# Where expert weights are loaded, and where the attention output is projected, in a Perceiver layer on one core

### What is the reference?

```python
# x: (1,128,256); context: (1,12544,256); all float32
def xattn(x, context):                       # 16 heads of 64
    q, k, v = x @ Wq, context @ Wk, context @ Wv
    attn = softmax(q @ k.T * 64 ** -0.5)     # over all 12544 context rows
    return (attn @ v) @ Wo
def linear_attn(x):                          # 16 heads of 16, features of 128
    q, k, v = split(x @ W_qkv.T)
    qp, kp = elu(q @ proj) + 1, elu(k @ proj) + 1
    return (qp @ (kp.T @ v) / (qp @ kp.sum())) @ W_out.T + b_out
def experts(x):                              # top 1 of 16, at most 10 tokens each
    combine, dispatch = route(x @ gate_w.T)
    return combine @ (gelu((dispatch @ x) @ w1) @ w2)   # w1: 256x1024, w2: 1024x256 for each expert
x = x + xattn(layernorm(x), ctx)
x = x + linear_attn(layernorm(x))
x = x + experts(layernorm(x))
```

### Which lines change?

- There are 20 places for expert weights instead of 17. The attention and gate weights (`tail_w`) no longer have a buffer of their own; they go into the buffers of the context chunk, loaded between the turns of the last chunk. One more unit is prefetched in the second chunk, and the place under `tail_w` and one in `Vall` are used too.
- ScalarE issues no weight loads any more. SyncE issues nine of them behind the last turn, and the next ones as buffers come free.
- `Oacc` is laid out so that the contexts of a pair of heads are contiguous, and it is divided in place. Division, transposes and the product with `Wo` go in four groups: pairs 0 to 3, 4 and 5, 6, 7. The first three groups are done ahead of or around the weighing of the last pairs.
- Of the transposes of the attention weights, the last two (and their copies by ScalarE) move behind the product with `Wo`.

```diff
-PREFETCHED = 3
+PREFETCHED = 4
...
-        Oacc = sb("Oacc", [P, H, VW])
+        Oacc = sb("Oacc", [P, HP, 2 * VW])
+        O = [Oacc[:, j, 1:1 + P] for j in range(HP)]
...
-        ARENA = 22016
+        ARENA = 22528
...
-        tail_w = sb("tail_w", [P, 9 * D])
+        tail_w = late_mem[:, raw_at:raw_at + 9 * D]
...
+        TAIL_SLOT = -(-raw_at // UNIT)
+        unit += [late_mem[:, n * UNIT:(n + 1) * UNIT] for n in range(LATE_UNITS) if n != TAIL_SLOT]
...
+        unit += [Vf[:, 0:UNIT], late_mem[:, TAIL_SLOT * UNIT:(TAIL_SLOT + 1) * UNIT]]
         unit += [Wo_sb[:, :, :].rearrange("p j d -> p (j d)"), bd[:, :, :].rearrange("p k n -> p (k n)"),
                  Pf[:, 0:UNIT], WT[:, :]]
...
+        TAIL_BANK = (4, 5, 6, 0, 1)
+        O_GROUPS = ((0, 4), (4, HP - 2), (HP - 2, HP - 1), (HP - 1, HP))
...
+                    if i == NC - 1 and k < 5:
+                        load_tail(k)
 
             sp.wait_ge(s_ready, T_ALL)
-            for n in range(EARLY_UNITS, KEY_UNITS):
-                load_unit(sp, PREFETCHED + n)
-            for n in range(KEY_UNITS, EXP_UNITS):
-                load_unit(sp, PREFETCHED + n)
+            sp.wait_ge(wT_ps, 3)
+            for n in range(PREFETCHED, PREFETCHED + EXP_UNITS - 1):
+                load_unit(sp, n)
             sp.wait_ge(pv_done, T_ALL)
-            for n in range(EXP_UNITS, LATE_UNITS):
-                load_unit(sp, PREFETCHED + n)
+            for n in range(PREFETCHED + EXP_UNITS - 1, PREFETCHED + LATE_UNITS):
+                load_unit(sp, n)
+            sp.wait_ge(wT_ps, 5)
+            load_unit(sp, PREFETCHED + LATE_UNITS)
...
                     if last and k == HP - KEYS_AHEAD:
-                        act.wait_ge(lo_done, NC * PER_CHUNK)
-                        for n in range(EARLY_UNITS):
-                            load_unit(act, PREFETCHED + n)
+                        for n in range(3):
+                            take_tail(n)
...
-            for n in range(2):
+            for n, (j0, j1) in enumerate(O_GROUPS):
                 act.wait_ge(OT_ps, n + 1)
-                nc.scalar.copy(OT[:, 4 * n:4 * n + 4, :].rearrange("p j l -> p (j l)"), bk(n)).then_inc(OT_ready, 1)
+                nc.scalar.copy(OT_all[:, j0 * P:j1 * P], bk(4 + j0 // 4)[:, j0 % 4 * P:(j0 % 4 + j1 - j0) * P]
+                               ).then_inc(OT_ready, 1)
+            for n in (3, 4):
+                take_tail(n)
             root(1)
...
-            dve_.wait_ge(summed, T_ALL)
-            link(v.reciprocal(den, Oacc[:, :, DH]))
-            for n in range(2):
...
+            def normalise(n):
+                j0, j1 = O_GROUPS[n]
+                dve_.wait_ge(summed, T_ALL - HP + j1)
+                link(v.reciprocal(den[:, j0:j1, :], Oacc[:, j0:j1, 0:P + 2:P + 1]))
+                for e in range(2):
+                    values = Oacc[:, j0:j1, 1 + e * DH:1 + (e + 1) * DH]
+                    ins = v.tensor_tensor(values, values, den[:, j0:j1, e].unsqueeze(2).broadcast_to([P, j1 - j0, DH]),
+                                          ALU.mult)
+                ins.then_inc(O_ready, 1)
+
+            normalise(0)
+            normalise(1)
+            add_values(NC - 1, HP - 2, 1)
+            normalise(2)
+            add_values(NC - 1, HP - 1, 1)
+            normalise(3)
...
+            pe.wait_ge(wT_ready, 3)
+            pe.wait_ge(s_rest, 16 * (2 + H))
+            turn_O(0)
+            turn_O(1)
+            weigh(NC - 1, HP - 2)
+            project_O(0)
+            project_O(1)
+            turn_O(2)
+            project_O(2)
+            weigh(NC - 1, HP - 1)
+            turn_O(3)
+            project_O(3)
+            turn_tail(3)
+            turn_tail(4)
             pe.wait_ge(wT_ready, 5)
...
```

More of the change, by code:

```diff
@@ L111, in perceiver_layer @@
         Wv_part = [split_w[:, 1, s] for s in range(2)]
+        raw_at = place[0]
         raw = part(CT * D).rearrange("p (j k) -> p j k", j=CT)
@@ L123, in perceiver_layer @@
         PT = [[PT_all[:, (2 * b + s) * 2 * ROWS:(2 * b + s + 1) * 2 * ROWS] for s in range(2)] for b in range(2)]
+        part(UNIT // 4)
         assert place[0] == ARENA
@@ L127, in perceiver_layer @@
         Wk_sb, Wq_sb, Wv_sb = [early[:, n * UNIT:(n + 1) * UNIT].rearrange("p (k n) -> p k n", k=KH) for n in range(3)]
-        tail_w = sb("tail_w", [P, 9 * D])
+        assert 9 * D <= CT * D * 2
+        tail_w = late_mem[:, raw_at:raw_at + 9 * D]
         Wqkv_sb = [tail_w[:, r * D:(r + 1) * D] for r in range(6)]
@@ L132, in perceiver_layer @@
         unit = [early[:, n * UNIT:(n + 1) * UNIT] for n in range(PREFETCHED)]
-        unit += [late_mem[:, n * UNIT:(n + 1) * UNIT] for n in range(LATE_UNITS)]
+        TAIL_SLOT = -(-raw_at // UNIT)
+        assert (TAIL_SLOT + 1) * UNIT >= raw_at + 9 * D
+        unit += [late_mem[:, n * UNIT:(n + 1) * UNIT] for n in range(LATE_UNITS) if n != TAIL_SLOT]
         def tiles_of(t):
@@ L189, in perceiver_layer @@
             xn_split = over.enter_context(nc.sbuf_tensor("xn_split", [P, 2, D], F32R))
-        den = Pf[:, 5 * BANK + 8 * NE:5 * BANK + 8 * NE + H]
+        den = sb("den", [P, HP, 2])
         zden = Pf[:, 5 * BANK + 8 * NE + H:5 * BANK + 8 * NE + 3 * H]
-        O = Vf[:, 0:INNER]
-        OT = Vf[:, INNER:2 * INNER].rearrange("p (j l) -> p j l", j=HP)
+        OT_all = qT_all[:, :].bitcast(F32)
+        OT = OT_all.rearrange("p (j l) -> p j l", j=HP)
         free = 2 * INNER
@@ L202, in perceiver_layer @@
         lg = Pf[:, 5 * BANK:5 * BANK + 8 * NE].rearrange("p (r e) -> p r e", r=8)
-        small = Pf[:, 6 * BANK + CS:6 * BANK + CS + 8]
-        oh = Pf[:, 6 * BANK:6 * BANK + CS]
-        of = Oacc[:, :, :].rearrange("p h d -> p (h d)")
+        late = 5 * BANK + 8 * NE + 3 * H
+        oh = Pf[:, late:late + CS]
+        small = Pf[:, late + CS:late + CS + 8]
+        of = Oacc[:, :, :].rearrange("p j d -> p (j d)")
         comb = of[:, 0:NE * CS]
         disp = diag[:, :]
-        dispT = O.rearrange("p (k n) -> p k n", k=KH)
-        combT = Vf[:, INNER:INNER + NE * CS].rearrange("p (q s) -> p q s", q=NQ)
+        dispT = OT_all.rearrange("p (k n) -> p k n", k=KH)
+        combT = Pf[:, late + CS + 8:late + CS + 8 + NE * CS].rearrange("p (q s) -> p q s", q=NQ)
         hh = qp
@@ L383, in _, with load_tail @@
             sp.dma_start(raw, ctx_chunks[1]).then_inc(raw_loaded, 16)
[L384 to L388, removed]
+            def load_tail(k):
+                if k == 0:
+                    sp.wait_ge(ctx_turned[(NC - 1) % 2], 16 * NC)
+                for r in (2 * k, 2 * k + 1):
+                    if r < 6:
+                        sp.dma_start(Wqkv_sb[r], W_qkv[r * P:(r + 1) * P, :]).then_inc(s_tail, 16)
+                    elif r < 8:
+                        sp.dma_start(Wout_sb[r - 6], W_out[(r - 6) * P:(r - 5) * P, :]).then_inc(s_tail, 16)
+                    elif r == 8:
+                        sp.dma_start(gate_sb, gate_w).then_inc(s_tail, 16)
             for i in range(NC):
@@ L475, in block_ @@
                     skip_first(pool, summed, i * HP + (k + 1 - HP))
-                    pair = Oacc[:, 2 * k:2 * k + 2, 0:DH + 1]
+                    pair = Oacc[:, k, 0:2 * (DH + 1)].rearrange("p (h d) -> p h d", h=2)
                     pool.tensor_tensor(pair, pair, alpha[:, hs].unsqueeze(2).broadcast_to([P, 2, DH + 1]),
@@ L574, in block_ @@
                         split_ctx(i + 1)
[L575 to L580, removed]
                     b = k % 2
@@ L588, in block_, with take_tail @@
                     if last and k == HP - KEYS_AHEAD:
-                        act.wait_ge(lo_done, NC * PER_CHUNK)
-                        for n in range(EARLY_UNITS):
-                            load_unit(act, PREFETCHED + n)
+                        for n in range(3):
+                            take_tail(n)
+            def take_tail(n):
+                act.wait_ge(wT_ps, n + 1)
+                nc.scalar.copy(WT[:, n * BANK:(n + 1) * BANK] if n < 4 else gateT[:, :, :].rearrange("p k n -> p (k n)"),
+                               bk(TAIL_BANK[n], BANK if n < 4 else KH * NE)).then_inc(wT_ready, 1)
             act.wait_ge(vone_ready, 1)
@@ L791, in add_values @@
                 got = bk(WEIGHED, 2 * (DH + 1)).rearrange("p (h d) -> p h d", h=2)
[L792 to L795, removed]
+                values, sums = O[k].rearrange("p (h d) -> p h d", h=2), Oacc[:, k, 0:P + 2:P + 1]
+                v.scalar_tensor_tensor(values, got[:, :, 0:DH], value_inv[:, par:par + 1], values, ALU.mult, ALU.add)
+                v.tensor_tensor(sums, sums, got[:, :, DH], ALU.add).then_inc(summed, 1)
             def block_(i, par, before=None, first=False, last=False):
@@ L826, in _ @@
             block_(NC - 1, 1, NC - 2, last=True)
-            for k in range(HP - WEIGH, HP):
-                add_values(NC - 1, k, 1)
-            dve_.wait_ge(summed, T_ALL)
-            link(v.reciprocal(den, Oacc[:, :, DH]))
-            for n in range(2):
```

(34 more changed lines are left out.)

### What does the profiler show before the change?

One profiled execution on the slowest core, in us unless ns is written; L12 is line 12 of the kernel. 1 busy time (PEld: TensorE's weight loads), 2 busy tenths in 40 slices (PEclk: granted clock), 3 DMA queues, 4 the chain that ended last, 5 costly groups with the idle time before them and its releaser, 6 DMA issues.

```text
span 1034.6 us, 24473 instructions
## 1 busy us (share of the span) xinstructions
PE 910.4 (88%) x9246; PEld 512.3 (50%) x9246; DVE 632.4 (61%) x1331; ACT 713.8 (69%) x973; POOL 575.4 (56%) x378
## 2 busy tenths in 40 slices
PE   4699979989999899999999999999999999657685
PEld 3255545555455455545555554555545555346332
DVE  6666646766667666666666666676666767413241
ACT  4687847877787787877868778787878887704131
POOL 3185753946749576674857658485674855510000
PEclk9899989999999999999999999999999999958598
DMA  8089896895968959696885968879596878994197
GB/s 274 19 156 192 175 236 108 152 171 92 217 116 176 149 112 196 110 202 108 157 161 110 211 110 183 138 136 174 104 202 120 157 135 134 209 331 155 41 368 247
DMA packets 497345, 169.14 MB, mean 163 GB/s; under 512 B 460881, under 2 KB 492386, under 8 KB 497250
## 3 DMA queue, kind: packets, MB, share of 16 engines
q1 hardware_dynamic: 495890, 162.45, 76.8%
q10 hardware_dynamic: 1360, 5.24, 1.3%
HBM read 51.92 MB, written 0.13 MB: 50 GB/s over the span
## 4 chain that ended last, share of the span: by engine, by line
PE 30%; issue 18%; DMA 13%; POOL 12%; ACT 9%; SPq 9%; DVE 7%; ACTq 0%; DVEq 0%; POOLq 0%
PE pair L941 30%; DMA late_mem<-Pall 10%; POOL Pall L473 10%; ACT late_mem L550 5%; SPq L373 3%; SPq L378 2%; ACT Vall L516 2%; DMA late_mem<-in_L_ffn_w_dram 1%; DVE pair L780 1%; DVE pair L777 1%; DMA bd<-in_L_ffn_w_dram 1%; SPq L398 1%; SPq L348 1%; SPq L407 1%; SPq L367 1%
## 5 line engine op out<-in xcount | busy, mean ns | idle before, releaser
L473 POOL TENSOR_TENSOR Pall<-late_mem,Pall 128x1792 f16<-128x1792 f32 x112 | 401.9, 3588 | 282.9 <-ACT alpha L586 145.8
L941 PE MATMUL pair<-late_mem 128*128 128x448 f16 (+1 forms) x2520 | 528.6, 366 | 10.1 <-DVE late_mem L720 9.9
L941 PEld LDWEIGHTS pair<-late_mem 128*128 128x128 f16 x2520 | 238.8, 98 | 283.4 <-issue 32.5
L731 DVE SCALAR_TENSOR_TENSOR Vall<-pair,Vall 128x512 f16<-128x512 f32 x196 | 129.0, 687 | 207.9 <-ACT Vall L516 207.9
L550 ACT ACTIVATE late_mem<-pair,negmax,columns 128x896 f32<-128x896 f32 x224 | 233.1, 1095 | 11.5 <-DVE negmax L785 11.5
L511 ACT ACTIVATE late_mem<-pair 128x448 f16<-128x448 f32 x222 | 120.6, 543 | 162.2 <-PE pair L941 160.9
L941 PE MATMUL pair<-Vall,late_mem 128*128 128x65 f16 (+1 forms) x4704 | 164.8, 195 | 52.7 <-DMA late_mem<-Pall 39.2
L941 PEld LDWEIGHTS pair<-Vall,late_mem 128*128 128x128 f16 x4704 | 157.9, 99 | 88.0 <-issue 71.4
L584 ACT CAST Pall<-late_mem 128x1792 f16<-128x1792 f32 x112 | 191.2, 1707 | 0.0
L941 PE MATMUL pair<-late_mem,qT 64*128 64x448 f16 x1344 | 148.2, 354 | 20.2 <-ACT late_mem L550 13.4
L777 DVE TENSOR_REDUCE pair<-pair 128x1 f32<-128x896 f32 x112 | 123.0, 1098 | 60.3 <-PE pair L941 60.2
(11 more groups left out here) (158 smaller groups left out, 403.2 us busy)
## 6 DMA issues: line engine op xcount, KB each, us to landing
late_mem<-in_L_ffn_w_dram SPq DMA_DIRECT2D x15, 1024.0 KB, 11.0
late_mem<-in_ctx_dram SPq DMA_DIRECT2D x14, 896.0 KB, 6.5
early<-in_L_ffn_w_dram SPq DMA_DIRECT2D x6, 1024.0 KB, 6.7
late_mem<-in_L_ffn_w_dram ACTq DMA_DIRECT2D x5, 1024.0 KB, 10.2
late_mem<-Pall SPq DMA_TRANSPOSE x224, 4.2
Wo_sb<-in_L_ffn_w_dram SPq DMA_DIRECT2D x2, 1024.0 KB, 8.2
bd<-in_L_ffn_w_dram SPq DMA_DIRECT2D x2, 1024.0 KB, 7.8
early<-in_L_xattn_Wk_dram SPq DMA_DIRECT2D x1, 1024.0 KB, 7.5
```

Of the source, the lines that this page charges most:

```text
L473: pool.tensor_tensor(P_part[b][1], P32[b], P_part[b][0], ALU.subtract).then_inc(plo_ready, 1)
L731: v.scalar_tensor_tensor(value_at(V_lo, half, j, DH), projected(at), KV_SCALE, value_at(V_hi, half, j, DH), ALU.mult, ALU.subtract).then_i ...
L941: return pe.matmul(out_, lhsT, rhs, start=start, stop=stop, skip_group_check=True)
```

### How long did it take before?

| what | value |
|---|---|
| measured time, median of 3 runs | 1036.11 us (1035.71 to 1037.54) |
| profiled execution, its own time | 1036.36 us |
| its span in the profile | 1034.6 us |
| TensorE busy | 910.4 us (88%) |
| VectorE, ScalarE, GpSimd busy | 632.4, 713.8, 575.4 us |
| HBM read | 51.92 MB |

### What was expected?

The prediction took DMA, at 394 GB/s with the engines full, to bound the experts at the kernel's end. Its terms, 8.5 + 5 - 2 + 7.9 = 19.4 us, took 1036.1 to 1016.7 us, range 1011.5 to 1022.

### What happened to the run time?

The edit saved 1.6% of the run time.

The changed kernel took 1020.58 us, median of 4 runs (1019.26 to 1023.48), against 1036.82 us of the kernel before (median of 4 runs, 1035.71 to 1037.97): a ratio of 0.984, 95% interval 0.9814 to 0.9867. That is 16.2 us less, inside the range forecast and 3.9 us above the likeliest value. The profiled execution took 1021.61 us, with a span of 1019.9 us.

A forecast was written before the change was run, and what follows sets the result against it.

The forecast's parts named there:

- Loads in the way of the turns: End of the pairs: five 1 MB weight loads in ScalarE's queue delay the last turns and last weighing; gain 8.5 us.
- The 1 us allowed for the loads queued directly behind the last turn: End of the pairs: loads queued behind the last turn may slow it; 1 us allowed within the 8.5 us gain.
- The output weights: Last weighing to the sum in x_sb, 10.3 us: with seven of eight head pairs done beforehand, about 5.3 us; gain 5.
- The table load brought to light: Behind the last weighing: two weight transposes and copies ahead of ScalarE's hidden 1.28 us table load expose about 2 us.
- Three loads fewer behind the first used group of expert weights: Experts, bound by DMA: twelve loads instead of fifteen after the first group's use; three at 2.65 us gain 7.9 us.
- The idle DMA: Before 980 us: the five more loads that must land earlier fit into idle DMA; no cost counted.
- The pair loop: Pair loop, about 900 of the 1036 us: keeps its instructions; no change in time counted.

### Why the prediction held, and which terms were off

**Main cause.** The kernel became 16.2 us faster (1036.82 to 1020.58 us) because three stretches near its end shrank. The wait for turns (the DMA transposes of the softmax weights) that weight loads had held up: last scores to last weighing 25.07 to 16.25 us (25.15 to 15.54 in a second trace of each kernel). The work between the last weighing and the first residual sum: 10.31 to 3.95 us (11.71 to 3.94). The wait for the last expert weights: the expert stage 58.29 to 50.49 us (56.58 to 50.08). Undone one at a time, on the same chip as the changed kernel at 1020.88 us, they gave 1027.12 us (four of the loads ahead of the turns again), 1029.52 us (the product with `Wo` behind the last weighing again) and 1029.9 us (17 places again). In the traces each gave back its own stretch, 11.1, 6.1 and 7.0 us; the rest of the three differences comes from other stretches, which also move between runs of the same kernel.

**Loads in the way of the turns: forecast 8.5 us, 8.8 and 9.6 in the two pairs of traces.** The prediction said that five loads in ScalarE's queue hold up the last turns and with them the last weighing. (From its own points, a start at 920.23 instead of 911 and 1 us allowed, the gain is 8.2 us and not 8.5.) With four of the loads back, one turn took 9.08 us to issue, and the last weighing came 11 us later after the last scores than in the changed kernel beside it. The loads stood in ScalarE's queue and the turns in SyncE's. This agrees with the Trainium skill, "DMA: Bandwidth & Descriptors", section "Rules for kernel authors", which says that transfers spread over issuing engines all run on the same 16 DMA engines and interleave. The 1 us allowed for the loads queued directly behind the last turn does not show. In the kernel with the product with `Wo` put back behind the last weighing, the last weighings waited for turns alone: the last one started 4.03 us after its turn was issued (911.25 to 915.28), with the loads queued behind it, and the one before 4.20 us (905.02 to 909.22), with none.

**The output weights: forecast 5 us, measured 6.4 and 7.8 in the two pairs of traces, 6.1 when undone.** The prediction had seven of the eight head pairs multiplied with `Wo` ahead of the last weighing. The sum counted 2.5 us for the last weighing, its length at the lower clock. TensorE had been busy with the early products just ahead of it, its granted clock rose from 0.50 to 1.00 of full speed during them, and the weighing ran at the higher level: 1.42 us. With the products put back behind it, that weighing took 2.46 us and the whole stretch 10.01 us.

**The table load brought to light: forecast 2 us lost, measured 1.1.** Two transposes of attention weights and ScalarE's copies of them were moved behind the product with `Wo`, ahead of a table load of 1.28 us that had been hidden. The direction was right and the size was taken too high: the two copies take 0.59 and 0.19 us, and the table load ends at 921.73, 1.1 us after VectorE's variance was ready at 920.60. With the transposes and copies put ahead, the stretch fell from 2.85 to 1.76 us.

**Three loads fewer behind the first used group of expert weights: forecast 7.9 us, measured 7.8 and 6.5 in the two pairs of traces, 7.0 when undone.** With 17 places in the changed kernel, the expert stage took 57.06 us against 50.08, with DMA full at 384 to 409 GB/s from 985 to 1015 us and the last weights in at 1022.5 us. That DMA sets the end was right; that 7.8 lies so near to 7.9 is luck. From the first load behind the first used group to the last landing, three loads fewer saved 8.8 us (982.86 to 1026.98 before, 975.25 to 1010.57 after). The prediction put the clock of the matmuls at nothing, and it moved the rest: the 58 matmuls behind the last landing took 5.34 us instead of 3.65, at a granted clock of 0.68 of full speed instead of 1.00, and the expert matmuls ahead of that first load came 0.7 us sooner to their end (5.84 us instead of 6.55). In the second trace of the kernel before these took 4.75 us, which is why its stage is 1.7 us shorter.

**The idle DMA was not free: the first step that failed.** The prediction said that the five more units that must land early fit into the idle DMA, and counted nothing for them. They do fit, but they keep DMA full while the linear attention runs, and there a wait of ScalarE grew from 1.60 to 4.18 us, and the stretch from the values to the key sums by 2.0 us. The profile names no engine as the cause of the wait ("issue"). The two lines are of the kernel before and of the changed kernel, each from its timeline:

```profile
947.52 0.63 ACT L615 ACTIVATE Pall<-Pall 128x512 f32<-128x512 f32 x1 [1.60 <-issue]
```

```profile
942.75 0.60 ACT L638 ACTIVATE Pall<-pair 128x512 f32<-128x512 f32 x1 [4.18 <-issue]
```

What the DMA queues did in these waits (packets, MB, share of 16 engines), first 945.5 to 947.6 us of the kernel before, then 941 to 942.8 us of the changed kernel:

```profile
q1 hardware_dynamic: 22, 0.09, 37.5%
q14 instruction: 2, 0.02, 2.5%
```

```profile
q1 hardware_dynamic: 188, 0.75, 101.5%
q14 instruction: 1, 0.01, 1.1%
```

Instruction packets arrive in both. In the three traces with little other traffic there (two of the kernel before, and the one of the kernel with four loads back ahead of the turns, whose weights were in sooner), the wait was 1.34 to 1.76 us; in the five with DMA full it was 3.9 to 4.4 us, and the one with the late product with `Wo` had two of them. Where the time goes can be seen from the start of the last instruction packet (queue q14) in the wait. In the changed kernel it starts at 941.23 us, 2.66 us into the wait, and ScalarE goes on 1.52 us later; with four loads back, where the same instruction waits, it starts 0.22 us into the wait, and ScalarE goes on 1.54 us later. So the added time lies ahead of the packet. That instructions are fetched through the same full DMA engines is the reading that fits all eight traces; no run changed the traffic alone, so it is not shown as the cause. The Trainium skill, "Runtime: NRT & Kernel Launch", section "Instruction fetch mechanics", says that an engine's sequencer fetches its next block of instructions by DMA while it runs the current one, and that the cost is mostly hidden. The instruction packets in these traces agree with the first part; if the reading is right, the cost was not hidden here.

**The pair loop was taken as unchanged: the second step that failed.** The prediction said that the loop keeps its instructions, and its sum took that to mean that it keeps its time. The last scores started 4.0 us later in the first trace of the changed kernel, and over two traces of the kernel before and six of the changed one and its variants the means are 895.97 and 899.67 us. One piece of it can be seen: at 463 us in the first trace of the changed kernel TensorE waited 1.96 us for a turn (0.86 before), then ran the next scores in 2.29 us instead of 1.31, at a granted clock of 0.66 of full speed from 465 to 470 us. At this place, between pairs 4 and 6 of chunk 6, three of the six traces of the changed kernel and its variants lost 2.9 to 3.4 us against the first trace of the kernel before, the other three lost 0.7 to 1.3, and the second trace of the kernel before lost 0.9. What share of the 4 us is the change's own stays open. Two causes are out: with three units prefetched, as before the change, the loop ended latest of all, and the chunk with the new loads of attention weights added nothing.

**The matmuls ahead of the values of the linear attention, counted at nothing too.** Another 1.2 us went there: sixteen of them took 3.78 us against 3.21, at a granted clock of 0.55 to 0.76 against 0.72 to 0.94. The stretch took 6.03 and 4.38 us in the two traces of the kernel before, and 6.50 to 7.26 us in the six others; why the clock was lower there was not tested.

In sum, by the first trace of each kernel: forecast 8.5 + 5 - 2 + 7.9 = 19.4 us; found 8.8 + 6.4 - 1.1 + 7.8 = 21.9, less 4.0 + 2.0 + 1.2 that the forecast did not have, which is the 14.7 us between the two spans (the medians of all runs are 16.2 apart). The three main mechanisms were right. That the time fell inside the range is in part luck: the losses left out came to 7.2 us, more than the 5.3 us from the forecast to the upper end of the range, and gains that came out 2.5 us above the forecast made up for a third of them. The measured 1020.58 us lies only 1.4 us below that upper end.

### What carries over to other kernels?

Keep bulk loads out of the queues while short transfers that someone waits for are still to come, whichever engine issues them, and put them directly behind the last one. Where a stage waits for DMA at its full rate, a transfer moved ahead of it is worth nearly its own duration (three of them 6.5 to 7.8 us here, at 2.65 us each), but a stretch filled with such transfers may no longer be free of charge for what computes there. Work with parts that are ready early should be done beside the wait for the last part: besides its own time it brought TensorE's clock up for the last part (1.42 us instead of 2.46).

### What did the runs show of the hardware?

- A turn of 0.46 MB in SyncE's queue took 9.08 us to issue with 4 MB of loads of ScalarE's queue ahead of it and 10.61 and 10.51 us with 5 MB (the two traces of the kernel before), and 1.6 us as the median of all turns of a trace.
- The same 42 matmuls of the last weighing took 2.46 us after TensorE had idled for about 3 us, at a granted clock of 0.50 of full speed, and 1.42 us after products had kept it busy, at 1.00: the two levels of its clock (1.2 and 2.4 GHz).
- A wait for nothing that the profile names was 1.3 to 1.8 us long with little DMA traffic and 3.9 to 4.4 us with DMA full; in the two waits told of above the engine went on 1.5 us after the start of an instruction packet.
- The end of the same pair loop moved by 3.1 us between the two traces of the changed kernel and the one with four loads back, with the loop's code the same in all three.
